# Masked attention's first query tile made inside the steps of the recurrence, and the first loads split by need

### What is the reference?

```python
# layer 0
x = residual + _mha(x, base_n, W_qkv, b_qkv, W_o, b_o)
residual = x
xn = _layernorm(x, g2, beta2)
U = (xn @ W_in.T + b_in) @ Bmat
def step(s, u_t):
    s = jax.nn.silu(s @ A.T) + u_t
    return (s, s)
_, states = jax.lax.scan(step, zeros, U.transpose(1, 0, 2))
ssm_out = jnp.einsum('tbs,sh->bth', states, Cmat)
x = residual + ssm_out
x = x + mod[:, None, :]
# layer 1
q = proj(x, Wq, bq); k = proj(ctx, Wk, bk); v = proj(ctx, Wv, bv)
scores = jnp.einsum('bhqd,bhkd->bhqk', q, k) / jnp.sqrt(d)
scores = jnp.where(mask == 0, -1e9, scores)
x = layernorm(softmax(scores) @ v @ Wo.T + bo + x)
```

### What was edited?

Two things. First, the loads: the first quad's contexts, the first 259 columns of the constants and the first quad's x are loaded first under one semaphore, the vectors and the first five weights under a second, the rest under the old one; the biases folded into layer 0 are made inside the first layer's third step instead of ahead of it. Second, in the first quad of layer 1 the first query tile of each lane (the state product over positions 0 to 127, the queries, the eight score and mask products of the row block, and its maxima) is made in steps 154 to 251 of the recurrence, eight pieces for each lane, 25 steps for one lane, in place of products without use. The context products start in step 12 instead of 30. After the recurrence `to_l1` and `rows` work on the second tile alone for that quad.

```diff
+FIRST_ROWS, ROW_STEPS = 154, 25
+ROW_PIECES = (0, 4, 8, 11, 14, 17, 20, 22)
...
     for l in range(LANES):
-        e.rows(a, l, a.row_groups)
+        e.rows(a, l, a.row_groups[first:])
...
-    short_attention(e, A_L1, lambda i: e.masks(A_A2, quad, i))
+    short_attention(e, A_L1, lambda i: e.masks(A_A2, quad, i), 1 if quad == 0 else 0)
...
-            for z in range(2):
-                sp.dma_start(CX[:, :, z * C:(z + 1) * C], ctxT).then_inc(loaded_x, 16)
-            sp.dma_start(CF[:, :], cf).then_inc(loaded_x, 16)
-            sp.dma_start(VEC[:, :], vectors).then_inc(loaded_x, 16)
-            sp.dma_start(XS[:, :, :], xT).then_inc(loaded_x, 16)
-            sp.dma_start(W[:, 0:5 * D], weights[:, 0:5 * D]).then_inc(loaded_x, 16)
+            early = 2 * P + 3
+            sp.dma_start(CX[:, 0:LANES, 0:C], ctxT[:, 0:LANES, :]).then_inc(loaded_first, 16)
+            sp.dma_start(CF[:, 0:early], cf[:, 0:early]).then_inc(loaded_first, 16)
+            sp.dma_start(XS[:, 0:LANES, :], xT[:, 0:LANES, :]).then_inc(loaded_first, 16)
+            sp.dma_start(VEC[:, :], vectors).then_inc(loaded_v, 16)
+            sp.dma_start(W[:, 0:5 * D], weights[:, 0:5 * D]).then_inc(loaded_v, 16)
+            sp.dma_start(CF[:, early:], cf[:, early:]).then_inc(loaded_x, 16)
+            sp.dma_start(CX[:, LANES:, 0:C], ctxT[:, LANES:, :]).then_inc(loaded_x, 16)
+            sp.dma_start(XS[:, LANES:, :], xT[:, LANES:, :]).then_inc(loaded_x, 16)
+            sp.dma_start(CX[:, :, C:2 * C], ctxT).then_inc(loaded_x, 16)
...
                 variance(aux(0), ALL)
                 yield
-                yield
+                if quad[0] == 0:
+                    fold_first()
+                yield
+                if quad[0] == 0:
+                    pe.wait_ge(first_ready, 2)
...
+            def fold_first():
+                pe.wait_ge(loaded_v, 16 * V_LOADS)
+                for i, (weight, bias) in enumerate(FOLDS_0):
+                    mm(aux(3)[:, i:i + 1], w(weight), vec(bias), start=True, stop=True).then_inc(first_folds, 1)
+                pe.wait_ge(first_ready, 1)
+                mm(aux(3)[:, FIRST_O:FIRST_O + 1], w("l0_o"), der("l0_v"), start=True, stop=True).then_inc(first_folds, 1)
...
             def turn(a, l):
+                if a is A_L0 and quad[0] == l == 0:
+                    pe.wait_ge(loaded_x, 16 * X_LOADS)
+                    pe.wait_ge(loaded_b, 16 * 2)
...
+            def row_piece(l, i):
+                if i == 0:
+                    if l == 0:
+                        pe.wait_ge(states, 1)
+                        pe.wait_ge(consts_made, 1)
+                        pe.wait_ge(*sig["km"].next("pe", ALL))
+                    claim([6], "joined", l)
+                    proj(BANK[2], NW[0:NS, N_AT["cmat"]:N_AT["cmat"] + P], H[:, 0:P, l], l, n=P)
+                elif i == 1:
+
+                    claim([6], "early_queries", l)
+                    proj(BANK[2][:, P:2 * P], w("l1_q"), x(l)[:, 0:P], l, n=P)
+                elif i < 6:
+                    if i == 2:
+                        claim([0, 1], "rowmax", l)
+                        pe.wait_ge(*sig["early_queries"].next("pe", l))
+                    for b in range(2):
+                        side, at = slice(64 * b, 64 * b + 64), P * (i - 2)
+                        mm(RING[0][:, 512 * b + at:512 * b + at + P], Q[side, l, 0:P], KM[side, l, at:at + P],
+                           start=(i == 2), stop=False, skip_group_check=True)
+                else:
+                    b = i - 6
+                    last = mm(RING[0][:, 512 * b:512 * b + 512].rearrange("p (h k) -> p h k", k=C), FILL[:, 0:P],
+                              NM_R[:, l * QT:l * QT + 1, :].broadcast_to([P, 8, C]), start=False, stop=True, skip_group_check=True)
+                    if b:
+                        last.then_inc(*sig["rows"].one(l))
...
-            first_context, spacing, pieces = 30, 4, 2 + LANES
+            first_context, spacing, pieces = 12, 4, 2 + LANES
...
+                elif 0 <= t - FIRST_ROWS < ROW_STEPS * LANES and (t - FIRST_ROWS) % ROW_STEPS in ROW_PIECES:
+                    row_piece((t - FIRST_ROWS) // ROW_STEPS, ROW_PIECES.index((t - FIRST_ROWS) % ROW_STEPS))
                 else:
                     mm(BANK[1][:, :], c["eye"], CB[:, 0:512], start=True, stop=True)
...
             dve.wait_ge(zeroed, 1)
-            dve.wait_ge(loaded_x, 16 * X_LOADS)
+            dve.wait_ge(loaded_first, 16 * FIRST_LOADS)
+            dve.wait_ge(loaded_v, 16 * V_LOADS)
...
             for i in range(3):
                 masks(A_L1, 0, i)
-            for done, upto in ((0, 128), (128, 224), (224, S)):
+            def add_states(done, upto):
                 if upto < S:
                     dve.wait_ge(scanned, upto)
                 dve.wait_ge(stepped, upto)
                 v.tensor_tensor(H[:, done:upto, :], H[:, done:upto, :], U[:, 1 + done:1 + upto, :], ALU.add).then_inc(states, 1)
+
+            quad[0] = 0
+            dve.wait_ge(x_folded, 3)
+            add_states(0, 128)
+            for l in range(LANES):
+                if l == LANES - 1:
+                    add_states(128, 224)
+                dve.wait_ge(*sig["proj"].next("dve", l))
+                v.scalar_tensor_tensor(out=x(l)[:, 0:P], in0=BANK[2][:, 0:P], scalar=MOD[:, l:l + 1], in1=x(l)[:, 0:P],
+                                       op0=ALU.add, op1=ALU.add).then_inc(*sig["joined"].one(l))
+                dve.wait_ge(*sig["proj"].next("dve", l))
+                plus(Q[:, l, 0:P], BANK[2][:, P:2 * P], der("l1_q"), "early_queries", l)
+                dve.wait_ge(*sig["rows"].next("dve", l))
+                v.tensor_reduce(MX[:, l, 0, :].rearrange("p (b h) -> p b h", b=2), RING[0][:, :].rearrange("p (b h k) -> p b h k", b=2, k=C),
+                                AX.X, ALU.max).then_inc(*sig["rowmax"].one(l))
+            add_states(224, S)
```

More of the change, by code:

```diff
@@ L47 @@
 FOLD_AT = 384
+FIRST_O = 8
 DERIVED = ["l0_k", "l0_q", "l0_v", "l0_in", "l0_o"] + [w for w, _ in FOLDS] + ["l1_x", "l1_q", "a1_x", "sa_x", "ca_x", "f3_x"]
@@ L101 @@
 W_LOADS = 2 + 2 * len(SLOT_PARTS) + 16
-X_LOADS = 6
+FIRST_LOADS, V_LOADS, X_LOADS = 3, 2, 4
 DONE = object()
 ALL = LANES
+FIRST_ROWS, ROW_STEPS = 154, 25
+ROW_PIECES = (0, 4, 8, 11, 14, 17, 20, 22)
 CONTEXTS = [(A_L1, 0), (A_A2, 0), (A_CA, 0), (A_A2, 1), (A_L1, 1), (A_CA, 1)]
@@ L118, in each, with short_attention @@
     return [to(l) for l in range(LANES)]
-def short_attention(e, a, between=lambda i: None):
+def short_attention(e, a, between=lambda i: None, first=0):
     for l in range(LANES):
-        e.rows(a, l, a.row_groups)
+        e.rows(a, l, a.row_groups[first:])
         if l:
@@ L355, in constants @@
     small[:, 0], small[:, 1], small[:, 2] = 1e-5, 1e-30, 1e-6
-    f32 = np.concatenate([center, mean, heads16, key_scale, heads8, ones_self.reshape(P, -1), ones_half.reshape(P, -1),
-                          ones_pair.reshape(P, -1), ones_wide, small, pick.reshape(P, -1), pick_pair.reshape(P, -1), ones_own.reshape(P, -1), sum_of], 1)
+    f32 = np.concatenate([center, mean, small, heads16, key_scale, heads8, ones_self.reshape(P, -1), ones_half.reshape(P, -1),
+                          ones_pair.reshape(P, -1), ones_wide, pick.reshape(P, -1), pick_pair.reshape(P, -1), ones_own.reshape(P, -1), sum_of], 1)
     minus = np.zeros((P, 8, P), np.float32)
@@ L386, in constants @@
     return np.ascontiguousarray(f32), np.ascontiguousarray(b16)
-F32_PARTS = dict(center=P, mean=P, heads16=8, key_scale=P, heads8=4, ones_self=128, ones_half=64,
-                 ones_pair=64, ones_wide=32, small=3, pick=4 * P, pick_pair=4 * P, ones_own=128, sum_of=P)
+F32_PARTS = dict(center=P, mean=P, small=3, heads16=8, key_scale=P, heads8=4, ones_self=128, ones_half=64,
+                 ones_pair=64, ones_wide=32, pick=4 * P, pick_pair=4 * P, ones_own=128, sum_of=P)
 B16_PARTS = dict(eye=P, fill=P, minus=8 * P, minus_pair=4 * P, dist=2 * P, tops=2 * P,
@@ L403 @@
 N_COLS = 2 * NS + 2 * P
-EVENTS = """center var proj rows cols den out maxt spread weighed turned returned inner
+EVENTS = """joined early_queries center var proj rows cols den out maxt spread weighed turned returned inner
 square square1 logvar dev rstd exp den_read den_log inverse levels gate kmb packed packed_q repacked staged high mid kq
@@ L552, in w, with tile_ahead, later @@
             return W[:, W_AT[name]:W_AT[name] + cols]
+        def tile_ahead(a, quad):
+            return a is A_L1 and quad == 0
+        def later(l, quad):
+            return slice(P if quad == 0 else 0, S)
         def vec(name):
@@ L589, in prob @@
             return (PT_L0 if a.hd == 16 else PT)[:, l, i * S:(i + 1) * S]
+        loaded_first = sem("loaded_first")
+        loaded_v = sem("loaded_v")
         loaded_x = sem("loaded_x")
@@ L763, in to_l1 @@
             def to_l1(l):
-                proj(bank(l, "summed"), NW[0:NS, N_AT["cmat"]:N_AT["cmat"] + P], H[:, :, LANES * quad[0] + l], l)
```

(30 more changed lines are left out.)

### What did one profiled run look like?

One profiled execution on the slowest core, in us unless ns is written; L12 is line 12 of the kernel. 1 busy time (PEld: TensorE's weight loads), 2 busy tenths in 40 slices (PEclk: granted clock), 3 DMA queues, 4 the chain that ended last, 5 costly groups with the idle time before them and its releaser, 6 DMA issues.

```text
span 1141.0 us, 18926 instructions
## 1 busy us (share of the span) xinstructions
PE 941.8 (83%) x8119; PEld 585.6 (51%) x8119; DVE 568.5 (50%) x965; ACT 578.0 (51%) x1073; POOL 38.9 (3%) x27
## 2 busy tenths in 40 slices
PE   4979999999978776688788899975776688688797
PEld 3555455554554344267565466452344257565456
DVE  2462500203477864553755525558774553755623
ACT  2333233331473777454677263364677564686363
POOL 3000000000010000003000000010000002100000
PEclk9888999998977999799999998987999799999999
DMA  8200000000000000000000000000000000000000
GB/s 230 74 0 1 1 1 1 1 1 1 1 1 1 1 1 1 1 2 1 2 2 2 1 1 19 1 1 1 1 1 1 1 1 1 1 2 2 1 1 19
DMA packets 13698, 10.91 MB, mean 10 GB/s; under 512 B 11248, under 2 KB 12528, under 8 KB 13232
## 3 DMA queue, kind: packets, MB, share of 16 engines
q1 hardware_dynamic: 13616, 9.70, 3.0%
HBM read 8.65 MB, written 1.05 MB: 9 GB/s over the span
## 4 chain that ended last, share of the span: by engine, by line
PE 59%; DVE 22%; ACT 16%; issue 2%; DMA 1%; SPq 0%; DVEq 0%; ACTq 0%
DVE MX L1775 9%; PE BANKS L1034 7%; PE BANKS L1244 6%; PE RING L1225 5%; PE RING L1176 4%; PE RING L1000 4%; DVE R L1819 3%; ACT R L1469 3%; PE RING L935 3%; ACT R L1384 2%; PE BANKS L1190 2%; ACT LV L1279 2%; ACT R L1455 2%; PE RING L717 2%; PE BANKS L710 2%; PE RING L1123 2%
## 5 line engine op out<-in xcount | busy, mean ns | idle before, releaser
L1775 DVE TENSOR_REDUCE MX<-RING 128x4 f32<-128x1024 f32 (+2 forms) x157 | 179.5, 1163 | 43.1 <-PE RING L880 29.2
L1421 ACT ACTIVATE R<-RING 128x1024 f32<-128x1024 f32 (+1 forms) x48 | 42.3, 880 | 143.2 <-PE RING L1005 143.2
L935 PE MATMUL RING<-R,Q 64*128 64x512 bf16 (+2 forms) x322 | 81.0, 563 | 32.9 <-DVE MX L1775 28.1
L1034 PE MATMUL BANKS<-R 128*32 128x256 f32 (+1 forms) x1152 | 83.9, 369 | 16.8 <-ACT R L1469 10.7
L1000 PE MATMUL RING<-Q,R 64*128 64x256 f32 (+1 forms) x556 | 86.3, 367 | 10.9 <-DVE MX L1775 4.0
L1505 ACT ACTIVATE HALVES<-RING 64x8 f32<-64x8 f32 x255 | 43.4, 170 | 101.7 <-PE RING L1225 101.7
L1244 PE MATMUL BANKS<-CB 128*128 128x512 bf16 x219 | 85.3, 390 | 0.0
L1225 PEld LDWEIGHTS RING<-HALVES,NW 64*64 64x64 f32 x510 | 47.9, 131 | 55.9 <-ACT HALVES L1505 51.2
L1455 ACT ACTIVATE R<-RING,QSC 128x1024 f32<-128x1024 f32 x43 | 47.6, 1107 | 46.1 <-PE RING L1005 46.0
L1225 PE MATMUL RING<-HALVES,NW 64*64 64x8 f32 x510 | 70.9, 210 | 0.0
L1176 PE MATMUL RING<-HN,W 128*128 128x256 f32 x256 | 60.5, 382 | 7.7 <-DVE HN L1538 5.5
(11 more groups left out here) (265 smaller groups left out, 1790.3 us busy)
## 6 DMA issues: line engine op xcount, KB each, us to landing
W<-in_weights SPq DMA_DIRECT2D x1, 1920.0 KB
XS<-in_xT SPq DMA_DIRECT2D x1, 1024.0 KB, 7.4
R<-in_maskT SPq DMA_DIRECT2D x2, 512.0 KB, 6.9
out<-XS SPq DMA_DIRECT2D x8, 128.0 KB, 2.0
CF<-in_cf SPq DMA_DIRECT2D x1, 983.5 KB, 5.6
W<-in_weights SPq DMA_DIRECT2D x1, 768.0 KB
CB<-in_cb SPq DMA_DIRECT2D x1, 712.0 KB, 8.9
CX<-in_ctxT SPq DMA_DIRECT2D x2, 256.0 KB, 3.7
```

Source lines behind the costliest of these rows:

```text
L935: last = mm(dst, q[side, t * P:(t + 1) * P], km[side, g * 512:g * 512 + n], start=True, stop=not a.mask)
L1034: last = mm(dst[32 * j:32 * j + 32, at:at + S], wt, src_of(u, t), start=not written[l, j], stop=left[l, kind, j] == 0, skip_group_check=True)
L1775: v.tensor_reduce(dst, src, AX.X, ALU.max).then_inc(*sig["rowmax"].one(l))
```

### How fast was the old version?

| what | value |
| --- | --- |
| median of 3 runs | 1142.5 us (1139.8 to 1145.6) |
| profiled execution, its own time | 1142.81 us |
| its span | 1141.0 us |
| PE, DVE, ACT busy | 941.8, 568.5, 578.0 us |
| mean granted TensorE clock | 0.928 |
| idle time of TensorE before its first product | 12.27 us |
| from issue to landing: half-length load of contexts (256 KB), constants (983.5 KB), x (1024 KB) | 3.7, 5.6, 7.4 us |
| recurrence, starts of ScalarE's step instructions | 128.74 us to about 268.4 us |
| from one step to the next, beside a product without use | 0.54 us (151.08 from 150.54) |
| the same, beside a context product | 0.63 us (151.71 from 151.08) |
| VectorE's last addition before step 12 would come (end of the folds) | 130.45 us, 0.15 us long |

### What was expected?

The prediction took one serial chain (loads, recurrence, opening of layer 1) as the bound: -7 -9 +4.5 +2 = -9.5 us, plus 1 us for a lower clock, gave -8.5 us, 1134 us, between 1127 and 1140 us.

### What happened to the run time?

Change in run time: +2.5%.

The changed kernel takes 1173.3 us (median of 4, 1162.9 to 1177.0) against 1142.8 us before: ratio 1.0253, 95% interval 1.0176 to 1.0329. It is slower by about 30 us; the forecast was 1134 us. The profiled execution is the fastest of the four, 1162.95 us with a span of 1161.1 us; the others took 1169.6, 1176.9 and 1177.0 us.

What follows compares the result with a forecast made beforehand.

Steps and rivals of the forecast that it cites:

- The loads bring the first layer 7 us forward.: Start of the kernel: 0.77 MB needed instead of 2.9 MB, centering products from 6 us instead of 16.06 us; -7 us.
- Four row blocks less and halved products behind the recurrence save 9 us.: First sum to second-pass scores: four row blocks fewer save about 5.3 us, halved state products and queries about 3.5 us.
- TensorE waits some 4.5 us in step 154 for states and masked keys.: In the recurrence: VectorE needs about 5.9 us from the last context product, so the in-order TensorE stands still; +4.5 us.
- The float32 pieces lengthen their steps by 0.09 us, 2 us in all; and 1 us for a lower clock behind the stall.: In the recurrence: 24 float32 pieces cost like context products, +2 us, mask pieces nothing; lower granted clock behind stall +1 us.
- The way to a slower kernel that was named: Steps 154 to 251: pieces and VectorE waits stretch each, clock drops, 15 us more; start gains only 4 us; slower 0.05.

### Why was the prediction wrong?

**The main cause.** From step 154 on the recurrence runs at half the TensorE clock. It is a chain of 255 short steps, and each takes 0.85 us at 1.2 GHz for 0.54 us at 2.4 GHz. In the profiled execution the clock is 1.00 up to 200 us, falls in 4.76 us in which TensorE waits for the states, and stands at 0.50 until close to 304 us. 101 steps times 0.31 us are 31 us; with the stall (5.3 us) and the pieces in float32 (24 products put into the steps for layer 1, some 0.18 us more each at this clock, 4 us) that is the 40.8 us by which the recurrence grew. The stall put alone into the kernel before, with the same work and none of these pieces, gave 1176.9 us for 1145.5 us.

**But the stall is only the first of several ways down.** With the stall removed and the pieces kept the kernel still took 1168.5 us: the clock halved within some 2.5 us of the first state product (the first piece of each lane, states times a matrix), with no idle time at all. One state product in place of one unused product in the kernel before cost 21 us (1165.7 us for 1144.6 us), and a single step with no product beside it 20 us (1164.6 us, a gap of 0.26 us). So one product less was enough to take the recurrence of the kernel before from the whole clock to half of it, and once down the clock does not come up by itself: in every profile in which it fell the steps stayed at 0.50 to the end of the recurrence, 89 us of steps in the changed kernel.

The trace of the kernel before already held such a fall, just behind its recurrence: TensorE idles 0.62 us ahead of the state products, and the clock stands at half from 270 to close to 277 us (windows of the kernel before, columns as above).

```profile
269.00:270.00 1.00, 0.40 (x1) 0.29 (x2) 0.47 (x2) 1.00 (x1) 0.00 (x0) 1.00 0.00 0
270.00:271.00 1.00, 1.00 (x3) 0.61 (x2) 0.23 (x1) 0.17 (x1) 0.00 (x0) 0.52 0.00 0
276.00:277.00 1.00, 1.00 (x3) 0.40 (x2) 0.51 (x2) 0.00 (x0) 0.00 (x0) 0.57 0.00 0
```

The Trainium skill ("TensorE: Matmul & The Clock Gate", "What's actually happening") puts it as "the default state is throttled, and activity releases the throttle". The trace agrees where 20 dense products, put behind the stall, brought the clock back at 219 us and where the row blocks did close to 304 us; but the busy share does not tell it, since with the stall removed TensorE was busy for 83.00 of 83.00 us and stayed at 0.50. The Trainium skill ("TensorE: Matmul & The Clock Gate", "A second HAM failure mode: psum-queue depth-cycling") tells of micro-idles between groups of products that make the clock swing between its levels. Here the one empty step is such a gap and is followed by the fall, but there is no swing, it stays low for 62 us.

Step by step:

- *The loads bring the first layer 7 us forward.* Right. The first centering product starts at 7.35 us instead of 16.06 us (6 us was the estimate), and the second quad's first product at 55.79 us instead of 65.04 us, 9.3 us. The 14.3 us at the first step hold 5 us more, since the half-clock spell in the second quad lasted from 79 to 82 us instead of 79 to 96 us; in five other profiles with the same loads the first step came 6.1 to 11.4 us earlier than in this profile of the kernel before. With the old loads it lay between 123.1 and 130.0 us in four profiles, with the new ones between 114.4 and 122.6 us in six; the means are 7.8 us apart.
- *Four row blocks less and halved products behind the recurrence save 9 us.* 7.7 us measured, so somewhat high. Both kernels spend part of this stretch at half clock: 270 to 277 us before, all of it up to close to 304 us after.
- *TensorE waits some 4.5 us in step 154 for states and masked keys.* Right: 4.76 us idle, and by the mechanism that was named: VectorE completes the states 5.9 us behind the start of the last context product (198.73 to 204.68 us), and TensorE asks for them 1.2 us behind it.
- *The float32 pieces lengthen their steps by 0.09 us, 2 us in all; and 1 us for a lower clock behind the stall.* This is the step that failed. The stall was priced by its length and the clock behind it by 1 us, for which no reason was given; the low clock cost 31 us in the steps. The pieces were priced by their busy time against that of context products, 0.63 us a step, and not by what they do to the clock. For the query and score pieces 0.09 us is right at full clock (0.63 us a step for 0.54 us), but a step with a state product takes 0.85 us, 0.31 us more: the product itself takes 0.70 us and not the 0.49 us of a context product. It is also the one that every fall without an idle time or an empty step followed.
- *The way to a slower kernel that was named: steps 154 to 251 longer by 0.15 us each and a lower clock, 15 us more, 1150 us.* The place is right (the pieces, the waits and the clock behind the stall). The recurrence grew by 40.8 us where 6.5 us were forecast, so the true size is 34 us, over twice that: the low clock alone adds 0.31 us to each step, to the end of the chain.

Without the loss of clock the sum would about stand, as an estimate from these numbers: -9.3, -7.7, +5.3 and, for the pieces at full clock, 20 x 0.09 + 4 x 0.31 = +3 us are -8.7 us, where -9.5 us was worked out. No run kept the clock to the end of the recurrence, so this is not shown.

**What stays open.** Why the state product is worse than the 36 context products, which never took the clock down: it reads its moving operand with a stride of 8 and runs on 64 rows, and no run separates the two. Nor does any run say why one state product is followed by the fall and the next is not: with an unused product behind every float32 piece three lanes passed at full clock in the profiled execution, the fastest, and the fall came behind the state product of the fourth and last. Six of the ten executions of that kernel took 1169 to 1177 us, and none of them has a profile. The three executions of the changed kernel at 1170 to 1177 us have none either; that they differ from the profiled one by the length of half-clock spells in the first layer is argued from the spread of its first step in other profiles, not shown.

### What carries over to other kernels?

Where a serial chain keeps TensorE's clock up by products without use, these are part of its speed: look at the granted clock of the stretch before taking any of them out, and price each change there by steps left times the difference of a step at the two clocks (here 0.31 us), not by its own length. A wait on a slower engine in such a chain costs its own 5 us besides, but one missing product of 0.39 us is enough. If a wait can't be avoided, keep TensorE busy through it (22 unused products held the clock at 1.00 here). Putting new work into steps that still carry the unused product helped and was not enough: at best three of four lanes passed at full clock, and the kernel still took 1149.1 us.

### What was not expected of the hardware?

- One gap of 0.26 us in a stream that was otherwise without idle time was followed by the halved clock some 1 us later, and cost 20 us.
- The busy share does not show it: at half clock TensorE counts as busy for 83.00 of 83.00 us and looks better used than ever. Only the clock column and the length of a known instruction (0.61 us for 0.39 us) tell.
- The low clock is stable under the very steps that keep the high one: the same products at the same places held 1.00 for 140 us in the kernel before, and did not lift it from 0.50 in 71 us behind the stall put alone into that kernel.
